# A butterfly moved from a stage of its own into an attention stage, and three smaller changes, in a two-layer transformer

### Which function is being tuned?

```python
x = x + L0_attn(ln(x))            # 16 heads, causal, then gelu and a projection
x = x + L0_xattn(ln(x), ctx, m)   # 16 heads of 8, mask m added: "cross0"
x = x + L0_ffn(ln(x))             # below
x = x + L1_attn(ln(x))            # 16 heads of 64, rotary: "rot"
x = x + L1_xattn(ln(x), ctx, m2)  # 16 heads of 8: "cross1"
x = x + L1_ffn(ln(x))             # router and 8 experts
...
# L0_ffn, D_HIDDEN = 512, 9 stages in each butterfly
h = jnp.einsum('bsd,dh->bsh', x, W_exp) + b_exp
h = butterfly(h, up_weights, D_HIDDEN)
h = jax.nn.gelu(h + up_bias, approximate=False)
h = butterfly(h, down_weights, D_HIDDEN)
y = jnp.einsum('bsh,hd->bsd', h, W_con) + b_con
return y + down_bias
...
# one stage of butterfly, s = 2**stage
w = weights[stage].reshape(nb, s, 2, 2)
na = w[..., 0, 0] * a + w[..., 0, 1] * b
nb2 = w[..., 1, 0] * a + w[..., 1, 1] * b
...
# L1_attn
q = (x @ wq.T + bq).reshape(Bx, Sx, H, DK).transpose(0, 2, 1, 3)
k = (x @ wk.T + bk).reshape(Bx, Sx, H, DK).transpose(0, 2, 1, 3)
v = (x @ wv.T + bv).reshape(Bx, Sx, H, DV).transpose(0, 2, 1, 3)
q, k = _rope(q, k)
```

### Which lines change?

The butterfly's 54 operations are issued on VectorE in cross0, four in each pair's step from step 2 on, at units 0, 2, 4 and 7, after the maxima; up and down share one pair of product buffers, and the weights come by SyncE's queue. A normalised x has features that sum to zero, so the last feature can be replaced by the constant 1 if the last row is subtracted from all other rows of the weights and replaced by the bias. That is done by two products (less_last and last_row) for W_exp in the gelu projection's block and for wq, wk and wv in the weights stage, and the feed-forward and rotary stages set the last feature to 1. So the rotary stage's bias products, the bias row's butterfly, and the value bias' product with the output weights are gone. In the rotary stage, hT's high and low parts are made at the start of unit 2, ahead of the other work. cross1 has four lanes in place of three. The output and expert weights are loaded during the rotary stage.

```diff
@@ setup_phase, GpSimd
+            pool.memset(v["last_row"][:], 0.0).then_inc(last_zero, 1)
+            pool.wait_ge(last_zero, 1)
+            pool.memset(v["last_row"][:, P - 1:P], 1.0)
+            pool.wait_ge(ident_ready, 1)
+            pool.tensor_copy(v["less_last"][:], v["ident"][:]).then_inc(last_zero, 1)
+            pool.wait_ge(last_zero, 2)
+            pool.affine_select(out=v["less_last"][:], in_=v["less_last"][:], compare_op=ALU.not_equal, fill=-1.0,
+                               base=1 - P, pattern=[[0, P]], channel_multiplier=1).then_inc(last_zero, 1)
+            pool.wait_ge(last_zero, 3)
+            pool.memset(v["less_last"][:, P - 1:P], 0.0)
@@ narrow_attention
-    LANES = 3
+    LANES = 4 if kind == "cross1" else 3
...
+            operation = lambda t, u: 4 * (t - 2) + (0, 2, 4, 7).index(u)
+            load_step = lambda k: 2 + (6 * (k - WEIGHT_RING + 1) + 3) // 4 if k >= WEIGHT_RING else k // 2
@@ narrow_attention, queue of SyncE
+            def load_stage(k):
+                for side in ("up", "down"):
+                    if k >= WEIGHT_RING:
+                        sp.wait_ge(stage_chain[side], STAGE * (k - WEIGHT_RING + 1))
+                    st = 8 - k if side == "down" else k
+                    of = a[f"L0_ffn_{side}_weights"][st:st + 1].rearrange("o k i j -> o (k i j)")
+                    sp.dma_start(v["w_" + side][:, k % WEIGHT_RING, :], of.to_broadcast([P, 2 * FH])).then_inc(
+                        stage_loaded[side][k % WEIGHT_RING], 16)
...
-                    if has(n - 3):
-                        sp.wait_ge(b_ready, 8 * (n - 2))
+                    if has(n - LANES):
+                        sp.wait_ge(b_ready, 8 * (n - LANES + 1))
...
+                if masked:
+                    if t == 0:
+                        sp.dma_start(v["down_even"][:], a["con_t"]).then_inc(con_loaded, 16)
+                    for k in range(9):
+                        if load_step(k) == t:
+                            load_stage(k)
+                    if t == NP:
+                        for side in ("up", "down"):
+                            sp.wait_ge(stage_chain[side], STAGE * 9)
+                        for i, name in enumerate(LATE):
+                            sp.dma_start(whole_weights(v, i), a[name]).then_inc(late_loaded, 16)
+                            for half in range(2):
+                                sp.dma_start(bias_half(v, i, half), a["L1_attn_b" + name[1]][:, half * 512:(half + 1) * 512]
+                                             ).then_inc(late_loaded, 16)
+            if masked:
+                sp.wait_ge(late_loaded, 16 * 3 * len(LATE))
@@ narrow_attention, GpSimd
-                        if t == LANES - 1:
+                        if t == 2:
@@ narrow_attention, VectorE, after the maxima of unit u
+                    if masked and u in (0, 2, 4, 7) and 0 <= operation(t, u) < 54:
+                        k, rest_of = divmod(operation(t, u), 6)
+                        side, other = ("up", "down") if rest_of < 3 else ("down", "up")
+                        if rest_of == 3 and k == 0:
+                            dve.wait_ge(con_loaded, 16)
+                        butterfly_operation(dve, v, side, k, rest_of % 3, stage_loaded[side], stage_chain[side], stage_chain[other])
@@ gelu_projection
+            act.wait_ge(exp_ready, 1)
+            act.copy(v["L0_ffn_W_exp"][:], expb[:])
+            pe.matmul(expb[:], v["less_last"][:], v["L0_ffn_W_exp"][:], start=True, stop=False)
+            pe.matmul(expb[:], v["last_row"][:], v["exp_bias_row"][:], start=False, stop=True).then_inc(exp_ready, 1)
@@ the butterfly
-def butterfly_stage(eng, k, tile, tmp, w, rows, loaded, chain, down):
+WEIGHT_RING = 2
+LATE = ["wqT", "wkT", "wvT"]
+
+
+def whole_weights(v, i):
+
+
+    return v["w_up"][:, i, :] if i < 2 else v["w_down"][:, 0, :]
+
+
+def bias_half(v, i, half):
+    if i == 2:
+        return v["down_even" if half else "up_even"][0:1, :]
+    return v["w_down"][0:1, 1, half * 512:(half + 1) * 512] if i else v["products"][0:1, half, :]
+
+
+def butterfly_operation(eng, v, side, k, part, loaded, chain, other):
+
+
+    down = side == "down"
     st = 8 - k if down else k
     s = 2 ** st
-    src = tile[0:rows, k % 2, :].rearrange("p (n two s) -> p n two s", two=2, s=s)
-
-    ws = w[0:rows, k % 2, :].rearrange("p (n s i j) -> p i j n s", s=s, i=2, j=2)
-    eng.wait_ge(loaded[k % 2], 16 * (k // 2 + 1))
-    if k:
-        eng.wait_ge(chain, STAGE * k)
-    for member in range(2):
-        weight = ws[:, member, :] if down else ws[:, :, member]
-        old = src[:, :, member, :].unsqueeze(1).to_broadcast([rows, 2, FH // 2 // s, s])
-        product = tmp[0:rows, member, :].rearrange("p (n o s) -> p o n s", o=2, s=s)
-        eng.tensor_tensor(product, old, weight, ALU.mult).then_inc(chain, 1)
-    eng.wait_ge(chain, STAGE * k + 2)
-    eng.tensor_tensor(tile[0:rows, (k + 1) % 2, :], tmp[0:rows, 0, :], tmp[0:rows, 1, :], ALU.add).then_inc(chain, 1)
+    tiles, tmp, w = [v[f"{side}_even"], v[f"{side}_odd"]], v["products"], v[f"w_{side}"]
+    if part == 2:
+        eng.wait_ge(chain, STAGE * k + 2)
+        eng.tensor_tensor(tiles[(k + 1) % 2][:], tmp[:, 0, :], tmp[:, 1, :], ALU.add).then_inc(chain, 1)
+        return
+    src = tiles[k % 2][:].rearrange("p (n two s) -> p n two s", two=2, s=s)
+    ws = w[:, k % WEIGHT_RING, :].rearrange("p (n s i j) -> p i j n s", s=s, i=2, j=2)
+    if part == 0:
+        eng.wait_ge(loaded[k % WEIGHT_RING], 16 * (k // WEIGHT_RING + 1))
+        if k:
+            eng.wait_ge(chain, STAGE * k)
+        if down or k:
+            eng.wait_ge(other, STAGE * (k + 1) if down else STAGE * k)
+    weight = ws[:, part, :] if down else ws[:, :, part]
+    old = src[:, :, part, :].unsqueeze(1).to_broadcast([P, 2, FH // 2 // s, s])
+    product = tmp[:, part, :].rearrange("p (n o s) -> p o n s", o=2, s=s)
+    eng.tensor_tensor(product, old, weight, ALU.mult).then_inc(chain, 1)
@@ weights_phase (its own SyncE, GpSimd, butterfly, splitting of the query and key biases and value bias product are removed)
+        halves = [(name, half) for name in LATE for half in range(2)]
+        scale = {"wqT": HD1 ** -0.5, "wkT": 1.0, "wvT": 1.0}
...
+            for j in range(NJ):
+                mm = pe.transpose(down_bank[:, j * P:(j + 1) * P], v["down_odd"][:, j * P:(j + 1) * P], v["ident"][:])
+            mm.then_inc(turned, 1)
+            for out, (name, half) in zip(banks, halves):
+                i, at = LATE.index(name), slice(half * 512, (half + 1) * 512)
+                pe.matmul(out[:], v["less_last"][:], whole_weights(v, i)[:, at], start=True, stop=False)
+                pe.matmul(out[:], v["last_row"][:], bias_half(v, i, half), start=False, stop=True).then_inc(less_done, 1)
...
+        @block.scalar
...
+            act.copy(v["W_down"][:], down_bank[:].rearrange("p (j d) -> p j d", j=NJ))
+            for i, (name, half) in enumerate(halves):
+                act.wait_ge(less_done, i + 1)
+                act.activation(v[name][:, 0, 4 * half:4 * half + 4, :], banks[i][:].rearrange("p (j e) -> p j e", j=4),
+                               ACT.Copy, scale=scale[name]).then_inc(highs, 1)
...
+        @block.vector
...
+            dve.tensor_copy(v["W_up"][:, 0, :], v["up_odd"][:]).then_inc(up_high, 1)
...
+            dve.tensor_tensor(v["W_up"][:, 1, :], v["up_odd"][:], v["W_up"][:, 0, :].bitcast(F32), ALU.subtract)
+            for i, (name, half) in enumerate(halves):
+                dve.wait_ge(highs, i + 1)
+                dve.scalar_tensor_tensor(v[name][:, 1, 4 * half:4 * half + 4, :], banks[i][:].rearrange("p (j e) -> p j e", j=4),
+                                         scale[name], v[name][:, 0, 4 * half:4 * half + 4, :].bitcast(F32), ALU.mult,
+                                         ALU.subtract)
@@ ffn_phase, and the same in rotary_attention
+            dve.memset(xn[:, :, :, D - 1:D], 1.0)
...
-                        apply_ln(dve, v, xn[:, p, b:b + 1, :], t * 2 + b, ln_done)
+                        n = t * 2 + b
+                        dve.tensor_scalar(xn[:, p, b:b + 1, 0:D - 1], v["x"][:, bass.ds(n, 1), 0:D - 1],
+                                          v["rstd"][:, bass.ds(n, 1)], v["shift"][:, bass.ds(n, 1)],
+                                          ALU.mult, ALU.add).then_inc(ln_done, 1)
@@ rotary_attention, SyncE
+            sp.dma_start(v["woT"][:], a["woT"]).then_inc(out_weights, 16)
+            sp.dma_start(v["L1_ffn_ew1"][:], a["L1_ffn_ew1"].rearrange("e d h -> d e h")).then_inc(expert_weights, 16)
+            sp.dma_start(v["L1_ffn_ew2"][:], a["L1_ffn_ew2"].rearrange("e h d -> h e d")).then_inc(expert_weights, 16)
+            sp.wait_ge(expert_weights, 32)
@@ rotary_attention, ScalarE (from after the copies of the unit to before them)
+                    if u == 2 and has(t):
+                        act.wait_ge(xT_ready, t + 1)
```

(94 more changed lines are left out.)

62 lines of the change are left out of this document (21 added, 41 removed).

### Where does the old version spend its time?

How to read it: one execution, slowest core, us unless ns; L and a number is a source line. 1 busy time by engine, 2 the same in 40 slices (tenths; PEclk the granted TensorE clock), 3 DMA queues, 4 the chain that set the end, 5 groups by cost and what they waited for, 6 DMA issues and landing times. The chain is left out here.

```text
span 1743.5 us, 44776 instructions
## 1 busy us (share of the span) xinstructions
PE 1376.9 (79%) x15998; PEld 1107.2 (64%) x15998; DVE 1168.1 (67%) x4097; ACT 799.2 (46%) x1968; POOL 779.6 (45%) x1107
## 2 busy tenths in 40 slices
PE   0698887759999920596999999999975688866998
PEld 0467666736666610494777777777753566655998
DVE  5577765556666669765877777777744576655777
ACT  1455554625555410251545555455552466553332
POOL 2877764063333156213665666666633544322000
PEclk9999999859999965698999999999996799986999
DMA  4333330044334133100000000000001444400000
GB/s 111 110 91 93 94 92 16 7 127 127 112 110 114 51 115 134 49 0 1 2 2 2 2 2 2 2 2 2 2 1 41 123 134 135 120 8 1 16 15 18
DMA packets 79947, 95.21 MB, mean 55 GB/s; under 512 B 11534, under 2 KB 71166, under 8 KB 74376
## 3 DMA queue, kind: packets, MB, share of 16 engines
q1 hardware_dynamic: 78312, 87.66, 17.7%
q10 hardware_dynamic: 1440, 4.98, 0.9%
HBM read 70.14 MB, written 21.00 MB: 52 GB/s over the span
## 5 line engine op out<-in xcount | busy, mean ns | idle before, releaser
L1255 POOL TENSOR_TENSOR rot_qk<-rot_turns 128x512 f32<-128x512 f32 x128 | 163.9, 1280 | 184.2 <-DVE rot_turns L1370 184.1
L554 ACT ACTIVATE cross_expT<-cross_scoreB 128x512 f32<-128x512 f32 x256 | 151.8, 598 | 126.6 <-PE cross_scoreB L723 124.6
L1290 ACT COPY rot_pT<-rot_turn 128x512 f32<-128x512 f32 x128 | 81.7, 639 | 226.8 <-PE rot_out L1453 221.1
L668 DVE CUSTOM_DVE_ANT_0 cross_seen<-cross_scoreA,cross_mask_q 128x128 bf16<-128x128 f32 x512 | 116.9, 287 | 81.2 <-PE cross_scoreA L723 81.0
L668 DVE CUSTOM_DVE_ANT_0 self_seen<-self_scoreA,v_causal 128x128 bf16<-128x128 f32 x512 | 113.5, 281 | 75.5 <-PE self_scoreA L723 75.5
L1246 POOL TENSOR_TENSOR rot_probs<-rot_probs,rot_inv 128x512 f32<-128x512 f32 x128 | 132.9, 1040 | 24.7 <-DVE rot_inv L1337 22.5
L1273 ACT ACTIVATE rot_probs<-rot_score,rot_negmax 128x128 f32<-128x128 f32 x512 | 142.1, 435 | 0.0
L1370 DVE TENSOR_TENSOR rot_turns<-rot_proj,v_rope_cos 128x512 f32<-128x512 f32 x128 | 88.0, 687 | 70.7 <-PE rot_proj L918 68.8
L661 DVE TENSOR_REDUCE cross_negmax<-cross_scoreA 128x4 f32<-128x512 f32 x128 | 87.7, 689 | 67.2 <-PE cross_scoreA L723 65.4
L723 PE MATMUL cross_scoreA<-cross_ks,cross_qs 125*128 125x128 bf16 x1024 | 105.1, 229 | 34.9 <-DMA cross_ks<-mask_scratch 24.9
L461 POOL TENSOR_SCALAR_AFFINE_SELECT self_expT<-self_expT 128x512 f32<-128x512 f32 x128 | 80.5, 635 | 63.6 <-ACT self_expT L554 63.4
(11 more groups left out here) (302 smaller groups left out, 4134.4 us busy)
## 6 DMA issues: line engine op xcount, KB each, us to landing
stack_scratch<-cross_part SPq DMA_DIRECT2D x32, 384.0 KB, 5.5
cross_qs<-stack_scratch SPq DMA_DIRECT2D x64, 192.0 KB
cross_ks<-stack_scratch SPq DMA_DIRECT2D x64, 192.0 KB
stack_scratch<-self_part SPq DMA_DIRECT2D x16, 384.0 KB, 4.9
self_qs<-stack_scratch SPq DMA_DIRECT2D x32, 192.0 KB
self_ks<-stack_scratch SPq DMA_DIRECT2D x32, 192.0 KB
bf_w_up<-in_L_ffn_up_weights SPq DMA_DIRECT2D x9, 512.0 KB, 3.9
bf_w_down<-in_L_ffn_down_weights ACTq DMA_DIRECT2D x9, 512.0 KB, 4.2
```

Source lines behind the costliest of these rows:

```text
L554: act.activation(expT[:, j % 4, :], scoreB[j % 2][:], ACT.Exp).then_inc(exp_done, 1)
L668: dve.tensor_tensor_reduce(seen[:, (8 * k + u) % 3, i, :], scoreA[u % 2][:, i * S:(i + 1) * S], hidden, -1.0, 3e38, ALU.add, ALU.min, to[: ...
L1255: pool.tensor_tensor(qk[:, n % 2, u % 2, u // 2], turns[:, i % 2, 0], turns[:, i % 2, 1, ::-1, :], ALU.add).then_inc(rotated, 1)
L1290: act.copy(pT[:, un % 2, :], turnb[:]).then_inc(pT_ready, 1)
```

### How fast was the old version?

| | us |
|---|---|
| time, median of 3 runs (1740.18 to 1744.41) | 1742.52 |
| the profiled execution, time and span | 1745.46 and 1743.5 |
| TensorE (PE) busy | 1376.9 (79%) |
| VectorE (DVE) busy | 1168.1 (67%) |
| ScalarE (ACT) busy | 799.2 (46%) |
| GpSimd (POOL) busy | 779.6 (45%) |
| cross0: end of its last operation on VectorE | 624.2 |
| weights stage, first operation of VectorE to end of its last | 625.3 to 721.0 |
| rotary: a projection half, from the start of its bias product to the start of the next half's | 0.48 |
| rotary: from the start of one of its later 256-column passes to the next | 0.12 |
| cross1: the wait for the first stacked keys | 9.09 |

### Did it help?

New time over old: 0.958, so faster.

The changed kernel took 1669.58 us (median, 1667.42 to 1670.64) beside 1742.86 us for the kernel before: a ratio of 0.958 with a 95% interval of 0.9563 to 0.9596, 73 us less.

What follows compares the result with a forecast made beforehand. VectorE's butterfly was taken to bound the weights stage, TensorE the host (first cross-attention) and rotary stages. Sum: 1742.5 - 81 + 18 - 42 - 8 + 2, about 1631 us; predicted 1630 us, range 1602 to 1656.

Steps and rivals of the forecast that it cites:

- the butterfly left a stage of its own: Weights stage: VectorE's butterfly alone keeps the kernel there; moving it into the first cross-attention removes about 81 us.
- The rotary stage: Bound by TensorE; 31 us from bias products plus 16.4 us from the rot_hT wait, of these 47 us 42 taken.
- what one bias product adds in TensorE's timeline: Rotary stage: each of 256 bias products costs 0.12 us, 31 us in all.
- The output product's wait for hT: Rotary stage: the output product's 16.4 us wait for rot_hT goes with the early low half.
- The weights stage that stays: Four transposes, twelve 512-column products and some short copies stay in the weights stage, an estimated 15 us.
- the gelu projection: Putting the bias row through the expansion weights costs 2 us.
- Cross0: First cross-attention: 1 us a pair exposed VectorE work, 14 us, plus 4 us for first weight loads, 18 us added.
- The fourth lane: Second cross-attention: recovers perhaps 10 of 24.9 us waiting for stacked keys, less 2 for clearing; 8 us gained.
- The strongest way to the other side: First cross-attention: longer pair chains and held-back stacks, 9 us over 16 pairs; rotary gives nothing; about 1750 us; slower 0.01.

### Why was the prediction wrong?

The main cause of the measured outcome was forecast rightly: the butterfly left a stage of its own, in which VectorE was busy and nearly nothing else ran. From cross0's last update to the feed-forward's first transpose the kernel takes 29.8 us where it took 102.6. With the rotary's changes and the fourth lane undone, and the butterfly's move and the biases through the last row kept, the kernel still took 1689.37 us, 54 of the 73 us faster; in its trace the rotary stage starts 55.8 us earlier than before (55.1 in the changed kernel) and is no shorter. The forecast, 1630 us, was 40 us too low, for the sizes of these terms and, with the fourth lane, for a sign:

1. The rotary stage, 42 us forecast, 19.0 measured, is the step that failed most. The prediction took what one bias product adds in TensorE's timeline, 0.12 us, times all 256 of them, 31 us. Two kernels make hT late; one has zero products ahead of both halves of each projection (and three lanes in cross1), the other has none. Between them the stage went from 531.0 to 522.0 us and a steady pair from 30.95 to 30.54: the products were worth about 9 us. Removing both took a projection from 0.96 us to 0.78 to 1.03 us: 0.55 us a pair, where 1.92 was forecast. Two things took the difference. First, a product ahead of a projection's first pass was nearly free: that pass holds 0.22 us without it, and product and pass together 0.24. With a zero product put back in the first half of each projection a steady pair stayed at 29.09 us. That the load of the projection's weights, 0.19 us, makes this gap fits the trace and was not tested. Second, time saved ahead of a dependency became a wait: with a zero product put back in the second half, eight times 0.12 us, a steady pair grew by 0.14 us only (29.23), since TensorE else stands before VectorE's turns and before the scores.
2. The output product's wait for hT, the transposed x that is read out of the bank they share, was put at its 16.4 us and did go: with the old order alone put back, a steady pair took 30.54 us in place of 29.08, 1.46 us more, 16 us over 11 steady intervals. The time rose by 10.7 us and the stage by 11 to 14. What makes that less than 16 is open.
3. The weights stage that stays was put at 15 us; it has 25. What was missed is the clock and the passes: twelve fp32 products of 512 columns are 24 passes, of 1.0 us each at 1.2 GHz and 0.53 at 2.4 GHz, and most of them ran at 1.2. With the six products of the bias rows left out, the kernel took 1654.84 us and the stretch to the feed-forward 16.7 us in place of 31.0: half the passes, and the rest mostly at the full clock.
4. The same kind of product costs the gelu projection 4.8 us, forecast at 2: its two products took from 304.49 to 308.53 us, 2 us each at clock 0.50, and ScalarE's copy and the table load before the gelu wait behind them.
5. Cross0 was forecast at +18 us and grew by 10.9, so this term was too large and hid part of the others' error. The butterfly's operations are shorter there than expected, 53.5 us in all and not 65 to 70: a product takes 1.1 us beside GpSimd's work. With 48 of the 54 operations made tiny and the loads kept, cross0 shrank by 3.6 us, and by 3 to 7 over all traces with the whole butterfly, so VectorE's work in front of the maxima is a third to a half of the growth. Of the rest, 3 us come after the last pair's transpose, where the loads of the rotary weights stand on the queue ahead of the last stacking: TensorE waits 1.3 us for a transfer for which it did not wait before, and the clock behind that is 0.83 and not 1.00.
6. The fourth lane was to bring 8 us, and it cost 3 to 6 (six traces with four lanes beside one with three). cross1 is 0.6 us shorter than before, but with three lanes after the move it was 219.5 us, 5.4 less than in the changed kernel. Three lanes had the even steady pairs too (the last nine intervals 11.02 to 11.12 us, 11.02 to 11.15 with four, 11.03 to 12.68 before) and waits for stacked keys of 16.6 us (17.5 with four, 24.9 before), so the prediction laid to the lanes a wait that left without them. What four lanes add is the clearing, which was priced at 2 us: TensorE waits 5.3 us while GpSimd clears the fourth lane, the fifth pair comes 14.8 us after the fourth (10.1 with three lanes, 11.0 before), and the first four intervals sum to 46.3 us, 40.6 with three lanes and 41.5 before. What else took 6 us from cross1 is open.

The strongest way to the other side, 9 us a pair in cross0, did not come: a steady pair there takes about 15.65 us, 15.17 before.

### What carries over to other kernels?

A stage in which one engine works alone is worth nearly its whole length when its work goes into the idle time of that engine elsewhere: here that stage lost 73 us and the host stage grew by 11. A small product is priced by taking it out of the timeline of starts, not by its columns: it can stand in a gap that is there anyway, and what it frees ahead of a dependency turns into waiting. What is put in front of a stage, such as a few fp32 products at the low clock or another lane to clear, delays all that follows. A wait for a buffer is not proof that another buffer helps: here the waits for keys fell with three lanes as with four. And transfers for the next stage that are issued on a queue in use hold back those that this stage still needs.

### What did the runs show of the hardware?

The granted clock fell, or never rose, while TensorE was busy without a break. In the weights stage of the changed kernel it was 0.93 from 645 to 649 us and 0.50 from 649 to 660 us, with 11.0 of 11 us busy; before it fell, the engine did fp32 products of 512 columns, of 128 rows and of a single row in turn. In the two runs with a zero product put back in one half of each rotary projection, the same stage ran at 0.50 from its first product to its last, with 21.0 of 21 us busy (646 to 667 us) in one and 22.0 of 22 (645 to 667) in the other. So in all six traces that have the single-row products the stretch from cross0's last output product to the feed-forward's first transpose is 31 or 34 us. It is 16.7 without them, and there the clock was 0.97 from 648 to 653 us. The Trainium skill, "TensorE: Matmul & The Clock Gate", in "What's actually happening", has it that activity releases the throttle; here 21 and 22 us of unbroken busy time did not release it, and in the changed kernel it was released for 3.3 us only. Whether the single-row products keep the clock down is not shown: without them the stage's products end 4 us after the clock rose.

A product of 128x512 on VectorE (two fp32 operands) took 1.04 us in the old weights stage once GpSimd was done with the bias row, 1.44 and 1.91 us on average in that stage, and 1.1 us in cross0 with GpSimd busy for 26 of 60 us.
